# Three spans for the sort by rule, batch 0's queries and keys by head, its maxima in quarters, and filler products in TensorE's waits

## The chip, the cores and the metric

One core of a Trainium2 chip runs the whole program. The metric is the device time of one execution in microseconds (us). The profile calls the engines PE (TensorE), with PEld for its weight loads, DVE (VectorE), ACT (ScalarE), POOL (GpSimd) and SP (SyncE); SPq and ACTq are the DMA queues that SP and ACT feed.

## The reference, cut to what matters

There are 8 batches of 512 tokens, width 64, 100 rule matrices, 8 heads of 32, and 8 experts of 128.

```python
h = einsum('bsd,bsde->bse', base_embeddings[x], rule_transform[token_rules[x]])   # the token's own 64x64 rule
n = layernorm(h)
q, k = einsum('btd,hrd->bhtr', n, Q), einsum('bud,hrd->bhur', n, K)
attn = softmax(einsum('bhtr,bhur->bhtu', q, k) / sqrt(64), axis=-1)
h = h + einsum('bhtd,hde->bte', einsum('bhtu,bud->bhtd', attn, n), VO)
n = layernorm(h)
h = h + top2_softmax_mixture(relu(n @ W1 + b1) @ W2 + b2)       # 8 experts, the best 2 by n @ Wg + bg + bias
```

## The kernel before, in words

The tokens are 32 chunks of 128, four chunks (J = 4) to a batch. The program has two parts.

**The sort by rule.** To apply each token's own 64x64 rule as dense products, tokens are sorted by rule through DRAM. POOL gathers each chunk's table rows (`fetch`, L434), DVE reads the rule out of them (`look`, L649 on), writes a one-hot `oh`, and ranks tokens that share a rule; PE counts the one-hots (`count`, L902 and L903), DVE turns the counts into a row for each token (`starts`, `slots`), POOL scatters the embeddings to `emb_sorted` (`place`, L442), which ACT's queue has filled with zeros before (L530). Sorted tiles of 64 tokens are then loaded in groups of eight tiles (512 rows, `load_pair`, L333), transposed (`turn`, L933), multiplied by their rules (`apply`, L942, eight products), copied to `y_out`, stored to `y_sorted` (L338), and gathered back batch by batch into `hbuf` (`bring`, L450). The last tiles of a span hold second tiles of crowded rules, so their rule is read from `trow` by register loads (`columns`). The chunks are sorted in two spans: chunks 0 to 7 (batches 0 and 1; 15 groups) before any attention, and chunks 8 to 31 (batches 2 to 7; 19 groups), whose groups run between the attention products of steps (-1, 14) to (0, 5).

**Attention and experts.** Every engine walks the same steps (b, k), b from -2 to 8 and k from 0 to 15. "Step n" below is 16b + k, so step 0 is (0, 0) and step 32 is (2, 0). At a step with 0 <= n < 128 PE does two products for the exponentials (L1041, `ks` by `qs`, 97 rows: the 97th carries minus the row's maximum), then the two products of probabilities by values that belong to the step (L1069). Twelve steps ahead (LEAD = 12) it computes two score tiles (L1057), whose row maxima DVE takes (L849, one for each of 32 tiles of a batch, two PSUM banks in turn). After 16 tiles PE transposes the maxima (`mt`, L1018), ACT negates them (L611), SP writes them into row 96 of `qs` (`max_row`, L394). Further work is hung on the steps by `aux_at`, through a ring of two PSUM banks: the transposes of the normed rows (`xT`, L988), the projections to queries and keys (`proj`, L992, L993: two products each, copied by ACT at L606, the low part by DVE at L872), the sorted groups (`rT`, `rule`), the output and expert products. The projections of a batch are rearranged into the stacked rows of `qs` and `ks` by 24 DMAs (`stack`, six for each two heads; L385, L388; for batch 0 half of them through ACT's queue, L552).

What sets the order around the change: each engine runs its instructions in the order of the program. DVE does a layernorm in seven pieces spread over steps (`N_AT` says where it begins, L753 is its first instruction and waits for `hbuf`), ahead of that step's row maxima. POOL's queue holds gathers, scatters and the `bring` gathers in one written order. SP's queue holds stores, stacks and maximum rows in one written order: in the loop over b it issues `stack(b + 2, 0)`, `stack(b + 2, 1)` and behind them `max_row(b + 1, 0)`. The first of these waits for the last projection of batch b + 2, and PE's first product of batch b + 1 waits for the last one:

```python
if 0 <= b + 2 < B:
    stack(b + 2, 0)
    stack(b + 2, 1)
if 1 <= b and b + 1 < B:
    max_row(b + 1, 0)
```

## Time and profile before

| | us |
|---|---|
| median of 3 runs | 641.7 |
| lowest, highest | 639.86, 647.54 |
| the profiled execution | 642.54 |
| its span | 640.7 |

The mean granted TensorE clock was 0.916 of full speed. Busy over the span: PE 81%, DVE 64%, ACT 45%, POOL 37%. A busy share says how long an engine worked, not whether another waited for it; that is read from the starts of instructions and from what ended the idle time before them.

### The profile page before, as it was taken

What the parts mean: (1) busy time and instruction counts of PE and PEld (TensorE: products, weight loads), DVE (VectorE), ACT (ScalarE), POOL (GpSimd) and SP (SyncE); (2) the same over time, 40 slices, a digit from 0 to 9 for tenths busy, and PEclk for the clock granted to TensorE, in tenths of its full rate; (3) what the DMA queues carried; (4) which work ended last, traced back from release to release, by engine and by line L of the source; (5) the groups of instructions that cost most, each with busy time, mean ns of one, the idle gap of its engine ahead of it and who ended that gap; (6) DMA issues with size and microseconds to landing.
All of it is one profiled execution on the core that took longest, in us unless ns stands there. A gap on an engine that the chain in (4) does not pass through costs nothing.

```text
span 640.7 us, 9098 instructions
## 1 busy us (share of the span) xinstructions
PE 521.7 (81%) x2604; PEld 278.0 (43%) x2604; DVE 410.5 (64%) x970; ACT 285.6 (45%) x548; POOL 239.3 (37%) x395
## 2 busy tenths in 40 slices
PE   0189335997798969999999999999998999988480
PEld 0058312465553334455445445545543544437240
DVE  5636767732048839888599689868759748356530
ACT  0114110265465534556555655665554565652250
POOL 5774277432237402203232241322224224228414
PEclk9999755597899979999999999999999999997876
DMA  8736208342821624404404312320440000000000
GB/s 248 280 92 156 57 25 197 100 106 59 211 77 28 149 68 99 101 10 91 101 2 99 84 27 56 90 64 1 100 109 1 2 12 1 10 2 9 1 8 8
DMA packets 21774, 47.03 MB, mean 73 GB/s; under 512 B 6240, under 2 KB 11552, under 8 KB 21664
## 3 DMA queue, kind: packets, MB, share of 16 engines
q1 hardware_dynamic: 15392, 32.23, 21.1%
q0 software_dynamic: 4752, 8.20, 5.0%
q10 hardware_dynamic: 1584, 6.03, 2.8%
q8 instruction: 24, 0.39, 0.2%
q14 instruction: 22, 0.18, 0.1%
HBM read 9.97 MB, written 11.01 MB: 33 GB/s over the span
## 4 chain that ended last, share of the span: by engine, by line
PE 61%; DVE 16%; POOL 6%; issue 5%; DMA 4%; ACT 3%; SPq 2%; ACTq 0%; POOLq 0%; DVEq 0%
PE bank L1069 15%; PE bank L1057 11%; PE bank L1041 8%; PE bank L942 6%; PE bank L1027 5%; PE bank L1008 4%; DVE mx L849 4%; POOL ctxT L434 3%; PE bank L1002 2%; PE bank L1003 2%; DMA ks<-qk_l 2%; DVE r_sb L867 2%; POOL r_sb L503 2%; DVE ln_s L769 1%; PE bank L933 1%
## 5 line engine op out<-in xcount | busy, mean ns | idle before, releaser
L849 DVE TENSOR_REDUCE mx<-bank 128x1 f32<-128x512 f32 x256 | 170.7, 687 | 89.7 <-PE bank L1057 86.7
L503 POOL TENSOR_TENSOR r_sb<-r_sb 128x256 f32<-128x256 f32 (+2 forms) x192 | 99.7, 519 | 287.1 <-DVE r_sb L884 187.1
L560 ACT ACTIVATE prob<-bank 128x512 f32<-128x512 f32 x256 | 138.6, 595 | 52.4 <-PE bank L1041 51.9
L1069 PE MATMUL bank<-prob,xa 128*64 128x512 f32 x512 | 139.0, 621 | 0.0
L1057 PE MATMUL bank<-ks,qs 96*128 96x512 f32 x256 | 121.8, 484 | 12.5 <-DVE mx L849 11.2
L1057 PEld LDWEIGHTS bank<-ks,qs 96*128 96x128 f32 x256 | 50.8, 199 | 128.6 <-issue 107.1
L1041 PE MATMUL bank<-qs,ks 97*128 97x512 f32 x256 | 89.0, 429 | 0.7 <-DMA qs<-negm 0.4
L600 ACT ACTIVATE r_sb<-bank,stay 128x512 f32<-128x512 f32 x64 | 43.0, 687 | 67.5 <-PE bank L1003 67.4
L1041 PEld LDWEIGHTS bank<-qs,ks 97*128 97x128 f32 x256 | 43.6, 193 | 19.6 <-issue 13.0
L942 PE MATMUL bank<-r_sb,eT 128*64 128x64 f32 (+1 forms) x544 | 44.2, 243 | 2.8 <-ACT y_out L580 1.5
L1069 PEld LDWEIGHTS bank<-prob,xa 128*64 128x64 f32 x512 | 25.4, 135 | 44.5 <-issue 41.9
L942 PEld LDWEIGHTS bank<-r_sb,eT 128*64 128x64 f32 x544 | 39.4, 154 | 10.2 <-issue 4.8
L450 POOL DMA_INDIRECT hbuf<-y_sorted,pos x32 | 30.6, 958 | 28.0 <-DMA y_sorted<-y_out 18.8
L434 POOL DMA_INDIRECT ctxT<-in_table,ids x32 | 32.3, 1011 | 13.7 <-issue 9.4
L442 POOL DMA_INDIRECT emb_sorted<-ctxT,pos x32 | 32.6, 1020 | 10.1 <-issue 9.4
L1027 PEld LDWEIGHTS bank<-stay,ctxT 128*128 128x128 f32 x256 | 33.5, 196 | 6.4 <-issue 2.4
L1027 PE MATMUL bank<-stay,ctxT 128*128 128x128 f32 x256 | 35.2, 282 | 0.4 <-DVE r_sb L884 0.4
L884 DVE TENSOR_TENSOR r_sb<-bank,rsum 128x512 f32<-128x512 f32 x32 | 22.1, 690 | 20.1 <-PE bank L1027 19.9
L1008 PE MATMUL bank<-r_sb,stay 128*64 128x512 f32 x128 | 32.1, 610 | 2.5 <-ACT r_sb L600 2.5
L606 ACT CAST qk_h<-bank 128x512 fp32r<-128x512 f32 x32 | 18.4, 588 | 30.7 <-PE bank L993 24.0
L872 DVE TENSOR_TENSOR qk_l<-bank,qk_h 128x512 fp32r<-128x512 f32 x32 | 21.6, 687 | 16.0 <-ACT qk_h L606 16.0
L1002 PE MATMUL bank<-xs,w_h 128*128 128x512 f32 x64 | 30.7, 479 | 1.2 <-DVE r_sb L884 0.7
(137 smaller groups left out, 604.7 us busy)
## 6 DMA issues: line engine op xcount, KB each, us to landing
qs<-qk_h SPq DMA_DIRECT2D x64, 128.0 KB, 2.3
ks<-qk_h SPq DMA_DIRECT2D x56, 128.0 KB, 2.4
qs<-qk_l SPq DMA_DIRECT2D x32, 128.0 KB, 2.4
ks<-qk_l SPq DMA_DIRECT2D x28, 128.0 KB, 2.4
emb_sorted<-front ACTq DMA_DIRECT2D x4, 608.0 KB, 10.1
y_sorted<-y_out POOLq DMA_DIRECT2D x19, 128.0 KB, 2.3
e_in<-emb_sorted POOLq DMA_DIRECT2D x9, 256.0 KB, 3.2
emb_sorted<-front ACTq DMA_DIRECT2D x3, 640.0 KB, 9.4
```

The source lines that it names most:

```text
L434: nc.gpsimd.indirect_dma_start(etok[:, c, :], None, table, bass.IndirectOffsetOnAxis(ap=ids[:, 1, c:c + 1], axis=0)).then_inc(e_got[c // Q ...
L503: nc.gpsimd.tensor_tensor(a[:, at:at + width], src[:, 0:width], src[:, width:2 * width], ALU.add).then_inc(S["pool_chain"], 1)
L560: nc.scalar.activation(prob[:, step % NPROB, u % 2, :], bank[u % NST][:], ACT.Exp, scale=SC).then_inc(S["exp_done"], 1)
L600: nc.scalar.activation(hid[:, i, :], ring(a)[:], ACT.Relu, bias=b1_f[:, i:i + 1]).then_inc(S["relu_done"], 1)
L849: V.tensor_reduce(mx[:, u // 16, u % 16:u % 16 + 1], bank[3 + n % 2][:], AX.X, ALU.max).then_inc(S["mx_done"], 1)
L942: last = M(out_[0:TS, s * D:(s + 1) * D], eT[:, g % 2, col:col + TS], r_sb[:, at_:at_ + D] if isinstance(at_, int) else r_sb[:, bass.ds(at ...
L1002: M(out_[:], w1_h[:, i * HID:(i + 1) * HID], xs[:, 1, :], start=True, stop=False)
L1008: last = M(out_[64 * t:64 * t + 64, :], w2_f[:, 2 * i + t, :], hid[:, 2 * i + t, :], start=True, stop=True)
L1027: last = M(out_[:, pair * 128:(pair + 1) * 128], ctxT[:, b % 2, pair, i * 128:(i + 1) * 128], vo_blk[:, pair, :, :].rearrange("p t e -> p ...
L1041: M(bank[u % NST][:], ks[:, ub % 2, h, ut * 128:(ut + 1) * 128], qs[:, ub % 2, h, :], start=True, stop=True).then_inc(S["st_ps"], 1)
L1057: M(bank[3 + n % 2][:], qs[0:96, nb % 2, h, tt * 128:(tt + 1) * 128], ks[0:96, nb % 2, h, :], start=True, stop=True).then_inc(S["s_ps"], 1)
L1069: last = M(bank[5][64 * hh:64 * hh + 64, :], xa[:, b % XAR, ut, :], prob[:, (16 * b + k) % NPROB, hh, :], start=(ut == 0), stop=(ut == J - 1))
```

## The change

The sort has three spans: chunks 0 to 3 (batch 0, 14 groups), 4 to 11 (batches 1 and 2, 15 groups) and 12 to 31 (batches 3 to 7, 18 groups). The second span's groups run from the end of the first to step -1, the third's from step 11 to step 20. Batch 0 has no `proj` and no `stack`: each head's queries and keys come out of PE already in their stacked rows (weights with each column block three times, `wide`), and ACT and DVE write them into `qs` and `ks`. Batch 0's score tiles run at steps -5 to 3 and its maxima go out in four quarters (`mq`, `quarter_row`). Batch 1's score tiles start at step 8, four a step. The first projections, transposes and layernorms move. Products that nobody reads (`keep_busy`) are put into steps -12, -6 and -5 to -2.

```diff
-    FIRST = 2 * J
-    SPAN = ((0, FIRST), (FIRST, NC))
+    SPAN = ((0, J), (J, 3 * J), (3 * J, NC))
+    QUARTER = ((0, J), (J, 3 * J), (3 * J, 5 * J), (5 * J, 7 * J), (7 * J, NC))
...
-        R_AT = [(-1, 14), (-1, 15)] + [(0, g // 3) for g in range(18)]
+        RULE_AT = {1: [-32] * 8 + [-6, -5, -4, -3, -2, -2, -1, -1],
+                   2: [11 + g // 2 for g in range(NG[2] + 1)]}
+        HEAD_AT = [-6, -6, -5, -4, -2, -1, 0, 1]
+        QROW_AT = [-3, -1, 1, 4]
+        def pair_at(j):
+            if j < 8:
+                return -5 + j // 2
+            return max(j - LEAD, (j - 8) // 2 - 1 if j < 16 else 8 + (j - 16) // 2)
         def x_at(nb):
-            return {1: (0, 2), 2: (0, 13)}.get(nb, (nb - 2, XT))
+            return {0: (-2, 4), 1: (0, 5), 2: (0, 12), 3: (1, 11)}.get(nb, (nb - 2, XT))
         def proj_at(nb):
-            return {1: ((0, 2), (0, 2), (0, 3), (0, 3)), 2: ((0, 14), (0, 14), (0, 15), (0, 15))}.get(
-                nb, [(nb - 2, k) for k in PROJ])
+            return {0: (), 1: ((0, 5), (0, 6), (0, 6), (0, 7)), 2: ((0, 12), (0, 13), (0, 13), (0, 14)),
+                    3: ((1, 12), (1, 13), (1, 13), (1, 14))}.get(nb, [(nb - 2, k) for k in PROJ])
...
+            todo += [("head", 0, 2 * h + t) for h in range(H) if HEAD_AT[h] == at_ for t in range(2)]
+            todo += [("mq", 0, q) for q in range(4) if QROW_AT[q] == at_]
+            todo += [("count", 2, t) for t in range(2) if at_ == 0]
+            todo += [("row", 2, 0)] if at_ == 5 else []
...
-            fetch(range(FIRST + 10))
-            pool.wait_ge(S["zeroed_0"], 16 * 3)
-            place(0, range(FIRST))
-            fetch(range(FIRST + 10, NC))
+            fetch(range(16))
+            pool.wait_ge(S["zeroed_0"], 16 * 4)
+            place(0)
+            fetch(range(16, 20))
+            pool.wait_ge(S["zeroed_1"], 16 * 4)
+            place(1)
+            fetch(range(20, 26))
...
             bring(0, 0)
-            pool.wait_ge(S["zeroed_1"], 16 * 4)
-            place(1, range(FIRST, FIRST + 2 * QC))
+            fetch(range(26, NC))
             values(0)
-            place(1, range(FIRST + 2 * QC, NC))
...
+            bring(1, 1)
+            pool.wait_ge(S["zeroed_2"], 16 * 6)
+            place(2)
+            bring(1, 2)
+            values(1)
+            pool.wait_ge(S["scattered_2"], 16 * (NC - 3 * J))
...
-            N_AT = {1: (0, 0), 2: (0, 10), 3: (0, 14)}
+            N_AT = {1: (0, 2), 2: (0, 8), 3: (1, 7), 4: (1, 12)}
+            SPAN2_AT = {-3: 2, -2: 2, 1: 1, 2: 1, 3: 2, 4: 2}
...
+                if kind == "head":
+                    pe.wait_ge(S["xs_ready"], 1)
+                    h = i // 2
+                    o = 4 * (2 * (i % 2) + h % 2) + h // 2
+                    M(out_[0:96, :], wd_h[:, o].rearrange("p r n -> p (r n)"), xs[:, 0, :], start=True, stop=False)
+                    last = M(out_[0:96, :], wd_l[:, o].rearrange("p r n -> p (r n)"), xs[:, 0, :], start=False, stop=True)
+                    last.then_inc(S["hd_ps"], 1)
...
+                        if a in (("xT", 0, 0), ("head", 0, 3)):
+                            keep_busy(3)
...
+                    if -5 <= 16 * b + k <= -2:
+                        keep_busy(3)
```

`SPAN2_AT` gives the steps at which DVE does pieces of the third span's sorting (its last `look` at steps -3 and -2, its `slots` at 1 to 4). ACT fills the third span's `emb_sorted` with zeros, six DMAs of 384 KB, right behind the first span's groups (`clear(2)`).

The order of POOL's queue shows where the scatters stand. Before, around the first `bring` (`pos` holds the rows, `hbuf` is what layernorm reads):

```order
L434 DMA ctxT<-in_table,ids 128x68 x14
L464 MEMSET xa 128x768
L450 DMA hbuf<-y_sorted,pos 128x64 [waits y_out0_1,y_out0_0,y_out0_2,y_out0_3,xa_set]
L450 DMA hbuf<-y_sorted,pos 128x64 x3
L442 DMA emb_sorted<-ctxT,pos 9728x64 [waits pos_ok,zeroed_1]
L442 DMA emb_sorted<-ctxT,pos 9728x64 x7
```

In the changed kernel, the same queue from the first `bring` on:

```order
L507 DMA hbuf<-y_sorted,pos 128x64 [waits y_out0_0,y_out0_3,y_out0_1,y_out0_2,xa_set]
L507 DMA hbuf<-y_sorted,pos 128x64 x3
L492 DMA ctxT<-in_table,ids 128x68 x6
L515 COPY xa<-xn 128x4x63 [waits xn_ready]
L507 DMA hbuf<-y_sorted,pos 128x64 [waits y_out1_3,y_out1_0,y_out1_2,y_out1_1]
L507 DMA hbuf<-y_sorted,pos 128x64 x3
L499 DMA emb_sorted<-ctxT,pos 9216x64 [waits pos_ok,zeroed_2]
L499 DMA emb_sorted<-ctxT,pos 9216x64 x19
L507 DMA hbuf<-y_sorted,pos 128x64 x4
```

The six gathers of chunks 26 to 31 now stand behind batch 0's `bring`, and batch 2's `bring` (the last row) behind the 20 scatters of the third span.

DVE's queue shows who waits for that. Before, around batch 2's layernorm at step 10:

```order
L849 TENSOR_REDUCE mx<-bank 128x1 [waits mt_ps,s_ps]
L849 TENSOR_REDUCE mx<-bank 128x1 [waits s_ps] x11
L753 TENSOR_REDUCE ln_s<-hbuf 128x4 [waits y_loaded2]
L754 TENSOR_SCALAR ln_s<-ln_s 128x4 [waits dve_chain]
L756 TENSOR_TENSOR ln_c<-hbuf,ln_s 128x256 [waits dve_chain]
L849 TENSOR_REDUCE mx<-bank 128x1 [waits s_ps,dve_chain]
```

In the changed kernel, behind the first span's last group (`look` of chunks 20 to 27, then batch 0's layernorm):

```order
L729 CAST rule<-ctxT 128x8 [waits e_got3]
L702 TENSOR_SCALAR rule<-rule 128x8 [waits dve_chain]
L703 TENSOR_TENSOR rule<-rule 128x8 [waits dve_chain]
L704 TENSOR_SCALAR rule<-rule 128x8 [waits dve_chain]
L732 TENSOR_TENSOR oh<-cst,rule 128x800 [waits dve_chain]
L737 TENSOR_TENSOR same<-rule 128x8x16 [waits oh_ok]
L739 TENSOR_TENSOR same<-same,cst 128x8x8 [waits dve_chain]
L741 TENSOR_REDUCE rank<-same 128x8 [waits dve_chain]
L742 CAST rule_i<-rule 128x8 [waits dve_chain]
L852 TENSOR_REDUCE ln_s<-hbuf 128x4 [waits y_loaded0,dve_chain]
```

And there, around batch 2's layernorm at step 8:

```order
L994 TENSOR_TENSOR qk_l<-bank,qk_h 128x512 [waits qk_hi] x3
L852 TENSOR_REDUCE ln_s<-hbuf 128x4 [waits y_loaded2]
L853 TENSOR_SCALAR ln_s<-ln_s 128x4 [waits dve_chain]
L855 TENSOR_TENSOR ln_c<-hbuf,ln_s 128x256 [waits dve_chain]
L958 TENSOR_REDUCE mx<-bank 128x1 [waits mq_ps,s_ps,dve_chain]
```

Batch 0's layernorm now stands behind a wait for chunks 20 to 27, and the first row maximum of batch 1 (the last row) behind batch 2's layernorm.

## Rows read from the trace of the kernel before

**Rows 1.** The page, the chain that ended last: its share by engine.
```profile
PE 61%; DVE 16%; POOL 6%; issue 5%; DMA 4%; ACT 3%; SPq 2%; ACTq 0%; POOLq 0%; DVEq 0%
```

**Rows 2.** Windows by stage (length, busy of PE, PEld, DVE, ACT, POOL, granted clock, DMA share, GB/s).
```profile
0.00:43.67 43.67, 11.55 (x38) 6.49 (x39) 24.37 (x61) 3.14 (x5) 30.63 (x34) 1.00 0.66 211
43.67:70.41 26.74, 25.57 (x318) 21.59 (x318) 14.56 (x32) 11.03 (x30) 11.16 (x12) 0.94 0.55 138
70.41:87.72 17.31, 0.01 (x2) 0.03 (x1) 15.35 (x54) 0.00 (x0) 10.28 (x11) 0.57 0.16 37
87.72:126.00 38.28, 25.66 (x61) 12.94 (x61) 25.84 (x51) 5.75 (x12) 25.17 (x27) 0.50 0.53 129
126.00:183.09 57.09, 47.91 (x385) 32.45 (x384) 14.66 (x32) 31.94 (x71) 14.99 (x25) 0.90 0.48 121
183.09:261.50 78.41, 69.59 (x274) 31.93 (x273) 56.55 (x120) 37.98 (x73) 32.23 (x42) 0.96 0.35 82
261.50:640.70 379.20, 341.39 (x1534) 172.53 (x1532) 259.21 (x622) 195.79 (x358) 114.88 (x247) 0.96 0.17 40
```

**Rows 3.** PE's timeline (start us, us, engine, line, operation, idle before and its releaser).
```profile
32.97 9.48 PE L954 MATMUL bank<-cst 128*128 128x384 f32 x20 [3.32 <-POOL mark L445]
...
87.72 1.09 PE L988 MATMUL bank<-cst,xn 128*128 128x128 f32 x4 [17.30 <-DVE xn L778]
...
133.86 0.72 PE L1041 MATMUL bank<-qs,ks 97*128 97x512 f32 x2
...
141.10 0.73 PE L1041 MATMUL bank<-qs,ks 97*128 97x512 f32 x2
...
155.04 0.73 PE L1041 MATMUL bank<-qs,ks 97*128 97x512 f32 x2
...
164.95 0.73 PE L1041 MATMUL bank<-qs,ks 97*128 97x512 f32 x2
...
185.34 0.63 PE L1041 MATMUL bank<-qs,ks 97*128 97x512 f32 x2
...
187.49 0.63 PE L1041 MATMUL bank<-qs,ks 97*128 97x512 f32 x2
...
233.82 0.59 PE L1022 MATMUL bank<-cst,srow 8*128 8x8 f32 x4 [5.27 <-DVE qk_l L872]
```

**Rows 4.** POOL's timeline, same columns.
```profile
26.67 0.95 POOL L434 DMA_INDIRECT ctxT<-in_table,ids  x1 [0.30 <-issue]
...
38.75 0.97 POOL L442 DMA_INDIRECT emb_sorted<-ctxT,pos  x1 [0.30 <-issue]
...
74.38 0.95 POOL L450 DMA_INDIRECT hbuf<-y_sorted,pos  x1 [16.34 <-DMA y_sorted<-y_out]
...
184.07 0.61 POOL L338 DMA_DIRECT2D y_sorted<-y_out  x1 [0.47 <-ACT y_out L580]
```

**Rows 5.** DVE's timeline at the layernorms of batches 0 and 3.
```profile
82.21 0.42 DVE L753 TENSOR_REDUCE ln_s<-hbuf 128x4 f32<-128x256 f32 x1
...
193.41 0.42 DVE L753 TENSOR_REDUCE ln_s<-hbuf 128x4 f32<-128x256 f32 x1 [0.74 <-DMA hbuf<-y_sorted,pos]
```

**Rows 6.** SP's timeline: first stack of batch 0, then first and last stack of batch 3.
```profile
96.28 0.53 SPq L385 DMA_DIRECT2D qs<-qk_h  x1
...
243.78 0.51 SPq L385 DMA_DIRECT2D qs<-qk_h  x1
...
250.67 0.60 SPq L388 DMA_DIRECT2D ks<-qk_l  x1
```

**Rows 7.** The page's groups: xcount, busy us, mean ns, idle before.
```profile
L849 DVE TENSOR_REDUCE mx<-bank 128x1 f32<-128x512 f32 x256 | 170.7, 687 | 89.7 <-PE bank L1057 86.7
```

**Rows 8.** DMA issues: count, KB each, median us from issue to landing.
```profile
hbuf<-y_sorted,pos POOLq DMA_INDIRECT x32, 2.4
qs<-negm SPq DMA_DIRECT2D x16, 8.0 KB, 1.8
```

**Rows 9.** Window in which the clock is low during a stretch of groups (columns of rows 2).
```profile
150.00:155.00 5.00, 4.90 (x38) 3.91 (x36) 0.00 (x0) 2.63 (x6) 2.29 (x4) 0.54 0.34 90
```

More of the change, by code:

```diff
@@ L391, in max_row @@
             def max_row(b, half):
-                sp.wait_ge(S["negm_ready"], 2 * b + half + 1)
+                sp.wait_ge(S["negm_ready"], 2 * (b - 1) + half + 1)
                 sp.dma_start(qs[96:97, b % 2, 4 * half:4 * half + 4, :].rearrange("o h (t n) -> o (h t) n", n=128).bitcast(F32),
                              negm[:, half, :].bitcast(F32)).then_inc(S["m_in"], 16)
-                sp.wait_ge(S["m_in"], 32 * b + 16 * half + 16)
-            for b in range(-2, B + 1):
+                sp.wait_ge(S["m_in"], 32 * (b - 1) + 16 * half + 16)
+            sp.wait_ge(S["ones_ok"], 1)
+            ones_row(0)
+            quarter_row(0)
+            for g in range(late, BASE[2]):
+                sp.wait_ge(S["y_ok"], g + 1)
+                store_group(sp, g)
+                if g == late + 1:
+                    quarter_row(1)
+            quarter_row(2)
+            quarter_row(3)
+            sp.wait_ge(S["trow_ok"], 3)
+            sp.wait_ge(S["zeroed_2"], 16 * 6)
+            ones_row(1)
+            for g in range(4):
+                stack(1, g)
+            for b in range(B + 1):
                 if 0 <= b - 1 < B:
@@ L727, in _ @@
-            for hh in range(2):
-                r = slice(64 * hh, 64 * hh + 64)
-                V.tensor_tensor(vo_blk[r, :, hh, :], vo_blk[r, :, hh, :], vo_row0[r, :, :], ALU.subtract).then_inc(S["w_ok"], 1)
-            V.tensor_scalar(gi[:], ramp_f[:, 0:NE], 1000.0, None, ALU.add).then_inc(S["w_ok"], 1)
-            later = chain(look(1, 2), look(1, 3))
+            for i in range(2):
+                run(look(i, i))
+                starts(i, bank[4], bank[5])
+                run(slots(i))
+                tile_rules(i)
+                if i == 0:
+                    keep_row(0, bank[5])
@@ L733, in _ @@
+            later = chain(low_parts(), look(2, 2), look(2, 3), look(2, 4))
             for g in range(NG[0]):
@@ L736, in _ @@
                 V.tensor_copy(y_out[:, g % 4, :], bank[2 + g % 2][0:TS, :]).then_inc(S["y_ok"], 1)
-                if 5 <= g < 9 or g >= 11:
-                    next(later, None)
-            run(later)
-            starts(1)
-            slots(1, 1)
-            slots(1, 2)
+                if g == 2:
+                    keep_row(1, bank[5])
+                if g < 5 or g in (6, 8, 10, 12):
+                    next(later)
+            for _ in range(4):
+                next(later)
             def layernorm(b, done):
@@ L827, in _ @@
                 for k in range(16):
-                    if (b, k) == (-2, 9):
-                        slots(1, 3)
-                        tile_rules(1)
+                    if 16 * b + k in SPAN2_AT:
+                        for _ in range(SPAN2_AT[16 * b + k]):
+                            next(later, None)
                     if k == 0 and 0 <= b - 2 < B - 2:
@@ L834, in _ @@
                     norms += [layernorm(nb, "xn_ready") for nb in range(1, B) if N_AT.get(nb, (nb - 3, 8)) == (b, k)]
-                    for _ in range((4 if k < 3 else 2) if b == 0 else 1):
+                    for _ in range(2 if b == 0 or b == 1 and k < 14 else 1):
                         while norms and next(norms[0], norms) is norms:
@@ L954, in _ @@
                 M(bank[6][:, 0:384], ident, cst[:, 0:384], start=True, stop=True)
+            for g in range(NG[0] - 2, NG[0]):
+                columns(g)
             for g in range(NG[0] + 1):
+                if g == 4:
+                    rule_row(1, bank[5])
                 if g < NG[0]:
-                    columns(g)
+                    if g not in tile_at:
+                        columns(g)
                     if g >= 2:
@@ L979, in aux @@
                 drained(pe, a)
+                if kind == "head":
+                    pe.wait_ge(S["xs_ready"], 1)
[4 more added lines that the diff above has]
+                    last.then_inc(S["hd_ps"], 1)
+                if kind == "mq":
+                    pe.wait_ge(S["mx_done"], 8 * (i + 1))
+                    nc.tensor.transpose(out_[0:2 * J, 0:128], mx[:, i // 2, i % 2 * 2 * J:(i % 2 + 1) * 2 * J], ident).then_inc(S["mq_ps"], 1)
+                if kind == "count":
+                    pe.wait_ge(S["oh_ok"], len(QUARTER))
+                    for c in range(NC - 3 * J):
+                        last = M(out_[:, 0:NR], ones_bf[:] if i else before[:], oh[:, c, :], start=c == 0, stop=c == NC - 3 * J - 1)
+                    if i:
+                        last.then_inc(S["ranked"], 1)
+                if kind == "row":
+                    rule_row(2, out_)
                 if kind == "rT":
```

378 lines of the change are left out of this document (227 added, 151 removed).

## The prediction

> **What bounds the kernel now.** I read the chain that ended last first: PE has 61% of it and DVE 16% [rows 1]. The windows by stage then show that PE is not one bound all along [rows 2]. From 261.50 us, the start of step 32, PE is busy 341.4 of 379.2 us at 0.96 of full clock: there PE is the bound, and the change leaves this stretch alone. All it can win or lose lies ahead, in 261.5 us with five stages: the first sort to 43.67, the groups of span 0 to 70.41, a wait in which PE does nothing for 17.3 us (the timeline puts 17.30 us in front of the first `xT`, [rows 3]), batch 0's projections and first score tiles (38.3 us, PE busy 25.7 of it at clock 0.50), and steps 0 to 31. So the question is when step 32 starts. All sums are made on the span of the profiled execution, 640.7 us; the execution took 642.54, which is 0.8 above the median of 641.7.
>
> **The first sort and span 0.** Sixteen gathers instead of 18 stand ahead of the scatters. POOL's next gather starts at 26.67 and its eighth scatter at 38.75, nine issues of 1.3 us later [rows 4]. Four scatters now begin at about 26.7 and the last has landed by 32.7, against 40.9: 8.2 us earlier. But the filler products that bridge to the first group wait for a mark behind the third scatter (now the second); they start at 32.97 and last 9.48 [rows 3]. The mark comes 4 us earlier, at 29.0, so they end at 38.6, and the first `turn` starts at 39.5 instead of 43.67. The groups took 26.7 us for 15 [rows 2], 1.7 with everything in a group; I take 1.4 off for the one that is gone and 2.9 for counts of later chunks that leave this stretch (estimates, from PE's busy time there over the 15 groups), and add 0.6 for the register loads: 23.0, so 62.5, and 63.2 with the last copy. Before, the first `bring` came at 74.38, 3.3 us after the last copy [rows 4]; now 66.5, and 2 more because `clear(2)` writes 2.36 MB in just this time: 68.5. (If zeros don't slow it: 66.5.)
>
> **Batch 0's layernorm.** DVE read `hbuf` at 82.21, 5.5 us ahead of `xT` at 87.72 [rows 3, 5]. By the order, `look` of chunks 20 to 27 stands ahead of it now, and chunks 26 and 27 are gathered only behind the four gathers of `bring`. Six issues of 1.27 from 68.5 give 76.1, 2.4 to land [rows 8] 78.5, the `look` 3.0, the layernorm 5.4: `xT` at 87.0. The 8.2 us won in front are gone. Were this wait hidden, `xT` would come at 77. Eight of span 1's groups run meanwhile in PE's former 17.3 us of nothing, and cost nothing.
>
> **From `xT` to step 0.** It took 38.3 us [rows 2]. What goes: the wait between the first stack DMA at 96.28 and the first score tile at 103.15, 6.9 us [rows 6], and four of 24 score tiles ahead of step 0, 2.5. What comes: seven groups of span 1 at 1.7 to 2.6 us each, 12 at the lower price (it follows below); 24 head products before step 0 instead of 16, 5; and what the filler products take where no wait hides them, 1 (18 at 9.48/20 = 0.47 us are 8.5 in all, the upper end). Sum 38.3 - 9.4 + 18 = 47: step 0 starts at 134.0, 8 us later than before. The fillers are meant to keep the clock up. At half clock over steps -5 to -2 the head and score products would cost about 15 us more; at full clock the stretch can fall to 31, which is the lower end.
>
> **Wait A, batch 2's rows.** The third span's rows (`pos`) are ready only in step 4. DVE must first do 12 maxima at 0.69 [rows 7], four head lows at 0.69, the rest of the sort's pieces (about 7.6: DVE was busy 15.35 us in the 17.3 us ahead of `xT`, 5.4 of it layernorm, [rows 2]) and batch 1's layernorm 5.4: 24, and 2 of waits for PE. So `pos` at 134 + 26 = 160. If DVE alone set it, from the first head at 89.4, 44 us of its work would give 133.5, the lower bound. Behind it POOL issues 20 scatters and then batch 2's `bring`: 24 issues of 1.3 and 2.4 to land are 33 us, so 193. DVE would have come to batch 2's layernorm, at step 8, at about 172. It is stuck there for 21 us, and behind it stand batch 1's first row maxima, so PE is stuck too as soon as both score banks are full. Before, this layernorm waited for a `bring` that had been done since long, because the second span's scatters stood far ahead.
>
> **Steps 8 to 20.** Steps 8 to 10 are DVE's: twelve maxima 8.2 and a layernorm 5.4, 13.6: 206.5. Then 18 groups at two a step. The price of a group: a step with three took 7.24 (133.86 to 141.10), one with none 2.15 (185.34 to 187.49), so 1.70; with register loads and a lower clock a step took 9.91 (155.04 to 164.95), so 2.59 [rows 3]. Twelve at 1.70 and six at 2.59 are 36, ten plain steps 21.5, batch 2's `xT` and projections and the row work 7.5: 65, so 271.5. Bounds: 18 at 1.70 (-5) and all at 2.59 (+11).
>
> **Wait B, batch 3's rows.** The last group now ends 2 to 3 steps ahead of batch 3's layernorm. Before, the last store was issued at 184.07 and that layernorm began at 193.41 [rows 4, 5], 9.3 us later, with nothing urgent behind it. Now 271.5 + 9.4 = 281, the row maxima are behind it again, and PE resumes at 283 instead of 278. Steps 24 to 30 took about 20 and get batch 3's projections, 5 more: 308.
>
> **Wait C, batch 2's maximum row.** The projections of batch 3 move from steps 21 to 25 to steps 28 to 30. The wait they met is gone: 5.27 us at 233.82 [rows 3], and about 4 of half clock behind it; this is inside the comparison, since I count up from step 8. But SP's queue issues twelve stack DMAs that wait for the last projection, and behind them the maximum row without which step 32 can't start. The twelve took from 243.78 to 251.3, 7.5 [rows 6], then 0.5 to issue and 1.8 to land [rows 8]; with the two copies ahead of them and a step of work beside it, PE waits 10.5, and does step 31 partly at half clock, 4.5. Before, the same queue was through by 251.3, 10 us before step 32. So step 32 at 308 + 15 = 323 instead of 261.5: 61.5 us later. 642.5 + 61.5 = 704, and 703 against the median.
>
> **Two rules of the Trainium skill.** The window 150 to 155 has PE busy 4.90 of 5 us at clock 0.54 [rows 9], behind a pause; so work behind a pause runs at the lower level (1.2 GHz) for some time. "TensorE: Matmul & The Clock Gate", section "HAM oscillation — how this bites in real kernels", says that an engine which stops between groups of matmuls for DMA falls back and starts the next group cold. By that rule the new waits A, B and C each cost a cold restart, and the fillers of steps -5 to -2 may not hold the clock between DVE's pieces; that is the third rival. "DMA: Bandwidth & Descriptors", section "Issuing engines are not separate DMA queues", says that all issuers share the same 16 DMA engines. By that rule ACT's zeros slow the stores and gathers of batch 0; the trace shows twelve such stack DMAs take 14 us from 96.28 with a full queue, against 7.5 from 243.78 [rows 6]. Without it the sum would be 2 us less.
>
> **The rivals.**
> 1. Faster. The mechanism is that POOL and DVE run ahead of PE: the `look` and wait A are hidden, `xT` is at 77.2, and PE's own work at full clock sets the pace. Then 77.2 + 2.4 + 31 gives step 0 at 110.6, 23 for steps 0 to 7 and 98 for steps 8 to 31: step 32 at 231.6, 30 us earlier, 612 us. It decides from `pos` at 105 or earlier. For it: PE has 17.3 us of nothing and 12.6 of 38.3 idle at half clock before. Against it: DVE's own work puts `pos` at 133.5 at best, 33 us of POOL follow, 166.5, and about 98 us of PE work remain, 264.5: the wait would have to be hidden by work that the order doesn't hold. I give it, with all that lies between it and -2%, 0.07.
> 2. Within 2%. `xT` comes 10 us earlier and DVE runs so far ahead that A, B and most of C go (-21 - 4 - 12): 704 - 47 = 657, and with the groups at 1.70 (-5) 652, the edge. 0.07.
> 3. The clock stays at half in steps -5 to -2: + 15, so 718. 0.15, on the forecast's side.
> 4. The forecast, with one of its waits smaller by what the others hide: the waits are in a row, and what makes one later can shorten the next. 0.71.
>
> **How the numbers follow.** The likeliest is 703. Its own range is 675 to 720: down by zeros that don't slow (2), a stretch to step 0 shorter by 8, a wait C half as long (7) and cheaper groups (5); up by rival 3. The range of 8 in 10 reaches lower, towards rival 2, because DVE's lower bound for `pos` would take 26 us away: 660 to 722. Over 2% slower is above 654.5, 2% being about what a measurement of this kernel can tell from no change: slower 0.86, same 0.07, faster 0.07.
>
> **What would show it.** Right: `xT` near 87 with a `look` right ahead of the layernorm; batch 2's layernorm waiting about 20 us for `hbuf`, with PE idle behind it; the same at batch 3's for a few us; step 32's first product released by the DMA of the maximum row after some 10 us; the stretch from there 379 us as before. Wrong: `pos` of the third span below 140, or a `bring` of batch 2 that lands before DVE reaches step 8; step 0 before 120; or no wait in front of step 32. Any two of these would bring the time to within 2% or below.

## The result and the profile after

The changed kernel took 708.56 us (median of 10 runs, 699.42 to 710.9), the kernel before 642.21 (10 runs, 639.21 to 647.54): ratio 1.0975, 95% interval 1.0918 to 1.1031. The profiled execution took 700.35, its span is 698.6 us. The changed kernel's executions lie around 700 or around 709, the profile is one of the first, and the ratio leaves out those more than 1.5% above the fastest of their kernel, which is why it is not 708.56 / 642.21 = 1.1033. Forecast were 703 us and a range of 660 to 722.

A word on counting, since several sums depend on it. PE issues its pairs of products for the exponentials one step ahead, so pair n + 1 opens the program's step n. The 126.00 and the 261.50 of the prediction are the starts of pairs 1 and 33. All comparisons below go by pairs, counted from 0; before, pair 0 came at 121.67.

The windows of the changed kernel, cut at the same events as [rows 2]: first `turn`, last rules of the first span (nearly), `xT`, pair 1, pair 7, pair 33, end (length, busy of PE, PEld, DVE, ACT, POOL, clock, DMA share, GB/s):

```profile
0.00:36.66 36.66, 10.59 (x47) 6.52 (x48) 25.43 (x78) 4.52 (x6) 25.18 (x29) 1.00 0.77 243
36.66:61.00 24.34, 22.02 (x263) 18.05 (x261) 16.04 (x31) 10.30 (x28) 18.55 (x15) 1.00 0.62 177
61.00:86.10 25.10, 11.94 (x125) 9.78 (x125) 7.42 (x27) 9.45 (x23) 9.55 (x10) 0.80 0.58 175
86.10:127.85 41.75, 34.32 (x231) 25.68 (x231) 22.54 (x41) 18.32 (x39) 0.39 (x1) 0.96 0.11 24
127.85:162.68 34.83, 23.77 (x108) 10.27 (x106) 26.30 (x64) 10.88 (x22) 9.24 (x10) 0.83 0.07 17
162.68:318.33 155.65, 109.25 (x606) 58.47 (x606) 62.97 (x128) 61.98 (x130) 55.79 (x77) 0.84 0.36 92
318.33:698.60 380.27, 341.53 (x1534) 172.44 (x1532) 260.83 (x623) 195.62 (x358) 121.96 (x252) 0.95 0.17 41
```

The last row answers to the last of [rows 2], 379.20 us with the same 1534 matmuls: 1.1 us of the 57.9 are lost there, the other 56.8 ahead of pair 33. Up to there PE was busy 180.3 us before (the sum of six rows) and 211.9 now, and idle 81.2 before and 106.4 now. So 31.6 us of the loss are more busy time and 25.2 more waiting. The groups of PE in the changed kernel up to 318.33 (the shapes, the count, then busy us, mean ns and idle time before them):

```profile
L1065 PE MATMUL bank<-r_sb,eT 128*64 128x64 f32 (+1 forms) x752 | 55.2, 229 | 12.1 <-ACT eT L638 5.9 <-ACT y_out L643 3.0 <-DVE qk_l L994 2.4
L1215 PE MATMUL bank<-ks,qs 96*128 96x512 f32 x88 | 41.9, 502 | 29.1 <-DVE mx L958 21.9 <-DMA ks<-qk_l 7.0
L1226 PE MATMUL bank<-prob,xa 128*64 128x512 f32 x128 | 41.9, 738 | 0.0
L1056 PE MATMUL bank<-cst,e_in 128*128 128x128 f32 x94 | 20.0, 300 | 7.3 <-DVE qs L967 3.3 <-issue 1.8 <-DVE ks L967 1.1
L1181 PE MATMUL bank<-cst 128*128 128x256 f32 x36 | 10.0, 419 | 0.0
```

And the same of the kernel before, up to 261.50:

```profile
L942 PE MATMUL bank<-r_sb,eT 128*64 128x64 f32 (+1 forms) x544 | 44.2, 243 | 2.8 <-ACT y_out L580 1.5 <-ACT eT L543 0.6 <-ACT negm L611 0.2
L1069 PE MATMUL bank<-prob,xa 128*64 128x512 f32 x128 | 35.4, 632 | 0.0
L933 PE MATMUL bank<-cst,e_in 128*128 128x128 f32 x68 | 15.8, 321 | 6.1 <-issue 3.0 <-DVE qk_l L872 1.9 <-DMA e_in<-emb_sorted 1.2
```

The 13 more groups cost 11.0 us in rule products and 4.2 in turns. The fillers are 10.0 (36 rows: each call shows as two). The products of probabilities are 128 in both, and take 6.5 us more, because more of them run at the lower clock: of 32 groups of four, 7 took about 1.98 us instead of 1.08, and only 1 did before. The rest about cancels: batch 0's heads and the projections take 23.9 us instead of the 15.5 of the projections before, the score tiles 4.1 less.

The three waits of the prediction are all there. DVE's and PE's timelines of the changed kernel (start us, us, engine, line, operation, idle before and its releaser), at batch 0's `look` and layernorm, `xT`, then wait A:

```profile
77.74 0.41 DVE L729 CAST rule<-ctxT 128x8 f32<-128x8 int32 x1 [18.94 <-DMA ctxT<-in_table,ids]
80.94 0.42 DVE L852 TENSOR_REDUCE ln_s<-hbuf 128x4 f32<-128x256 f32 x1
154.80 0.18 DVE L785 TENSOR_TENSOR pos<-slot_i 128x20 int32<-128x20 int32 x1
188.15 0.42 DVE L852 TENSOR_REDUCE ln_s<-hbuf 128x4 f32<-128x256 f32 x1 [18.25 <-DMA hbuf<-y_sorted,pos]
273.92 0.42 DVE L852 TENSOR_REDUCE ln_s<-hbuf 128x4 f32<-128x256 f32 x1 [4.88 <-DMA hbuf<-y_sorted,pos]
```

```profile
86.10 1.11 PE L1135 MATMUL bank<-cst,xn 128*128 128x128 f32 x4 [7.67 <-DVE xn L877]
176.03 0.79 PE L1215 MATMUL bank<-ks,qs 96*128 96x512 f32 x1 [7.00 <-DMA ks<-qk_l]
190.11 1.36 PE L1215 MATMUL bank<-ks,qs 96*128 96x512 f32 x2 [10.65 <-DVE mx L958]
275.88 0.77 PE L1215 MATMUL bank<-ks,qs 96*128 96x512 f32 x1 [4.68 <-DVE mx L958]
314.33 1.22 PE L1198 MATMUL bank<-qs,ks 97*128 97x512 f32 x2 [11.35 <-DMA qs<-negm]
```

DVE waits 18.25 us in front of batch 2's layernorm, 33.35 us after `pos`: that is 20 scatters, four gathers and a landing. PE's row reads this as "10.65 from a maximum", since it waits for what stands behind the layernorm; who looks at PE alone would blame DVE's speed. Wait B is the 4.88, wait C the 11.35, released by the maximum row. SP's queue shows why it is late:

```profile
303.58 0.51 SPq L427 DMA_DIRECT2D qs<-qk_h  x1
...
310.48 0.59 SPq L430 DMA_DIRECT2D ks<-qk_l  x1
311.11 0.87 SPq L436 DMA_DIRECT2D qs<-negm  x1
```

Where the two kernels stand to each other, by the start of pairs: -1.4 us at pair 0 (120.29 against 121.67), -20.4 at pair 7, because no groups lie in steps 0 to 5, -19.1 at pair 9, +1.6 at pair 10 (wait A), +39.5 at pair 21 (the third span's groups), +31.3 at pair 25 (the wait of 5.27 us is gone), +40.1 at pair 30 (wait B, batch 3's projections), +56.8 at pair 33 (wait C).

### The profile page after: what moved, and what is told of

It reads as the page before. It is cut to its first block, busy times and chain, and to the rows that moved or that the text cites. A ratio compares the mean times of both kernels' runs of the same rounds, so it can differ in the third digit from the quotient of the medians.

```text
span 698.6 us, 9823 instructions
## 1 busy us (share of the span) xinstructions
PE 553.4 (79%) x2906; PEld 301.2 (43%) x2906; DVE 421.5 (60%) x991; ACT 311.0 (45%) x603; POOL 240.7 (34%) x393
## 4 chain that ended last, share of the span: by engine, by line
PE 60%; DVE 16%; POOL 8%; issue 6%; DMA 5%; ACT 3%; SPq 1%; POOLq 0%; DVEq 0%
PE bank L1226 15%; PE bank L1215 10%; PE bank L1198 7%; PE bank L1065 6%; PE bank L1174 4%; PE bank L1155 4%; DVE mx L958 4%; POOL emb_sorted L499 3%; PE bank L1149 2%; PE bank L1150 2%; POOL ctxT L492 2%; DVE r_sb L989 2%; POOL r_sb L564 2%; DMA y_sorted<-y_out 1%; POOL hbuf L507 1%
## 5 line engine op out<-in xcount | busy, mean ns | idle before, releaser
L1226 PE MATMUL bank<-prob,xa 128*64 128x512 f32 x512 | 145.4, 648 | 0.0
L1215 PE MATMUL bank<-ks,qs 96*128 96x512 f32 x256 | 117.8, 469 | 34.5 <-DVE mx L958 27.1
L1215 PEld LDWEIGHTS bank<-ks,qs 96*128 96x128 f32 x256 | 48.8, 193 | 146.5 <-issue 117.6
L1065 PE MATMUL bank<-r_sb,eT 128*64 128x64 f32 (+1 forms) x752 | 55.2, 229 | 12.1 <-ACT eT L638 5.9
L1065 PEld LDWEIGHTS bank<-r_sb,eT 128*64 128x64 f32 x752 | 48.9, 141 | 21.6 <-ACT eT L638 6.5
L499 POOL DMA_INDIRECT emb_sorted<-ctxT,pos x32 | 34.5, 1078 | 29.2 <-DVE pos L785 19.9
L492 POOL DMA_INDIRECT ctxT<-in_table,ids x32 | 33.3, 1041 | 13.6 <-issue 9.1
L638 ACT COPY eT<-bank 64x256 f32<-64x256 f32 x66 | 24.2, 367 | 18.1 <-PE bank L1056 10.1
L369 POOL DMA_DIRECT2D y_sorted<-y_out x18 | 11.0, 610 | 60.7 <-ACT y_out L643 60.5
```

What stands on the lines that cost most here:

```text
L492: nc.gpsimd.indirect_dma_start(etok_0[:, c, :] if c < J else etok_late[:, c - J, :], None, table, bass.IndirectOffsetOnAxis(ap=ids[:, 1, c ...
L499: nc.gpsimd.indirect_dma_start(emb_sorted[i], bass.IndirectOffsetOnAxis(ap=pos[:, c:c + 1], axis=0), etok_0[:, c, 0:D] if c < J else etok_ ...
L1065: last = M(out_[0:TS, s * D:(s + 1) * D], eT[:, g % 2, col:col + TS], r_sb[:, at_:at_ + D] if isinstance(at_, int) else r_sb[:, bass.ds(at ...
L1215: M(bank[3 + n % 2][:], qs[0:96, nb % 2, h, tt * 128:(tt + 1) * 128], ks[0:96, nb % 2, h, :], start=True, stop=True).then_inc(S["s_ps"], 1)
L1226: last = M(bank[5][64 * hh:64 * hh + 64, :], xa[:, b % XAR, ut, :], prob[:, (16 * b + k) % NPROB, hh, :], start=(ut == 0), stop=(ut == J - 1))
```

## The experiments

The first four take one thing each out of the changed kernel. They and the later ones were measured beside the kernel before, on other chips than the result, so the ratio to it is given where there is one (1.0975 for the changed kernel). Pairs are read from the profile of each run; the changed kernel's own are 120.29 (pair 0), 191.27 (10), 314.33 (32), 318.33 (33) and 363.51 (48).

**Batch 2's gathers first.**

```diff
             bring(1, 1)
+            bring(1, 2)
             pool.wait_ge(S["zeroed_2"], 16 * 6)
             place(2)
-            bring(1, 2)
```

> The changed kernel with batch 2's four gathers issued ahead of the third span's 20 scatters (wait A's cause taken away, nothing else). My theory: DVE reaches batch 2's layernorm at 169.9 us and no longer waits 18.25 us. PE then meets what stood hidden behind that wait: batch 1's stack DMAs (it waited for them to 176.0) and the first loads of the third span's tiles, which can't be issued before the last scatter has landed (about 182.6, first group about 187 instead of 199). So the first product pair of step 11 at about 183 to 186 instead of 196.6, and the whole 10 to 13 us less: about 688 to 692 in the mode of the profiled run (700.35). Rival 1: the whole 18 us comes back, 682. Rival 2: DVE's or PE's own work sets this stretch and the wait only moves: less than 4 us.

Measured: 691.07 us (4 runs, 690.62 to 700.32), ratio 1.0834 (1.0747 to 1.0921). In its trace DVE begins batch 2's layernorm at 170.57 with no wait, pair 10 comes at 181.66 (9.6 earlier), pair 48 9.3 earlier. PE's wait that was hidden:

```profile
176.79 0.79 PE L1215 MATMUL bank<-ks,qs 96*128 96x512 f32 x1 [7.01 <-DMA ks<-qk_l]
```

So half of wait A's 18.25 us comes back, and where the other half stood PE now waits for batch 1's stacks. My theory held in its order; in size it falls just short: pair 11 at 186.95 where 183 to 186 was expected, and 9.3 to 9.6 us where 10 to 13 was.

**Batch 2's maximum row first.**

```diff
+                if b == 1:
+                    max_row(2, 0)
                 if 0 <= b + 2 < B:
                     stack(b + 2, 0)
                     stack(b + 2, 1)
-                if 1 <= b and b + 1 < B:
+                if 2 <= b and b + 1 < B:
                     max_row(b + 1, 0)
```

> The changed kernel with batch 2's maximum row ahead of batch 3's first two stacks in SP's queue (wait C's cause). My theory: PE's wait of 11.35 us in front of the product pair of step 32 (299.25 to 314.33) goes, the clock stays up behind it, and pairs 32 and 33 come 12 to 14 us earlier; the whole 12 to 13 us less, about 688 in the mode of 700.35. Rival: batch 3's stacks, now 2 us later, are then waited for at the score tiles four steps on, and less than 4 us stay.

Measured: 692.44 us (4 runs, 689.53 to 695.48), ratio 1.0807 (1.0747 to 1.0866). In its trace SP issues the row at 298.87, the wait is gone, pair 33 comes at 307.00 (11.3 earlier), but pair 48 only 8.0 earlier: batch 3's stacks now begin at 305.56 instead of 303.58, and PE waits for maxima (1.10 us in front of 308.74) and for a projection's copy (1.53 in front of 327.52), which it did not do at these places in the changed kernel. The wait was as I said, and a third of the gain went to others.

**The gathers of chunks 26 and 27 first.** `fetch(range(20, 28))` ahead of the first `bring`, `fetch(range(28, NC))` behind it.

> The changed kernel with the gathers of chunks 26 and 27 ahead of batch 0's bring, so that the look ahead of batch 0's layernorm can be done early. My theory: xT comes at about 80 instead of 86.1, and everything to step 10 moves with it: 5 to 6 us less in the whole, about 695 in the mode of 700.35. Rival 1: another wait (span 1's stores, DVE's pieces) takes its place by step 10 and nothing is left, 700. Rival 2: the two extra gathers push batch 0's bring back by 2.5 us, 3 us less.

Measured: 702.35 us (5 runs, 696.44 to 704.97), ratio 1.097 (1.0925 to 1.1015). `xT` comes at 80.42 (5.7 earlier), pair 0 at 115.07 (5.2), pair 10 at 187.77 (3.5), pair 48 at 359.49 (4.0). In this trace the `look` began at 65.25 already, and DVE waited for `hbuf` instead:

```profile
65.25 0.17 DVE L729 CAST rule<-ctxT 128x8 f32<-128x8 int32 x1 [7.12 <-DMA ctxT<-in_table,ids]
75.25 0.42 DVE L852 TENSOR_REDUCE ln_s<-hbuf 128x4 f32<-128x256 f32 x1 [7.07 <-DMA hbuf<-y_sorted,pos]
```

So the wait was real; 1.9 us of it are lost again between pairs 0 and 5, which took 31.7 us at clock 0.78 against 29.8 at 0.94. The gain shows in the trace alone: the ratio, 1.097, is no other than the changed kernel's.

**No fillers.** Both `keep_busy` calls out.

> The changed kernel without the filler products (the 18 that nobody reads, in steps -12 and -6 to -2). Left out: only products whose result nobody reads. The prediction priced the stretch from xT to the first exponential product at 47 us, and it took 34.2 at clock 0.95. Theory 1 (the fillers hold the clock): the clock of this stretch falls to 0.5 to 0.7 and it takes 8 to 15 us longer. Theory 2 (the seven rule groups between the heads hold it, the fillers only take time): the clock stays over 0.85, the stretch is 0 to 3 us shorter. I hold theory 2 somewhat likelier.

Measured: 709.39 us (median of 4 runs: 701.87, 703.84, 714.94 and 715.63), too wide a spread to show a few us; profiled 703.84. From `xT` to pair 0 the stretch is 36.4 us at clock 0.78, against 34.2 at 0.95. So the fillers do hold the clock, as theory 1 said, but it is worth 2 us here (pair 48 comes 2.0 later), as neither said. The groups and heads alone give 0.78.

Then the three edits together:

> The changed kernel with the three edits of the earlier runs together (batch 2's bring first, batch 2's maximum row first, gathers of chunks 26 and 27 first). Alone they moved the first product pair of step 48 by 9.3, 8.0 and 4.0 us. My theory: the waits stand one behind the other at different places, so the gains add up: about 21 us, 677 to 680 in the mode of 700.35. Rival (they cover for each other, or SP's and POOL's queues meet again): 12 us or less, 688 or more. In both cases it stays over 2% slower than the kernel before, because PE was busy 211.9 us up to pair 33 instead of 180.3, and this part of the loss doesn't hang on the waits.

Measured: 676.19 us (4 runs, 672.36 to 677.02), 1.050 of the kernel before (1.0424 to 1.0576). Pair 48 comes 23.8 us earlier than in the changed kernel, where the three alone gave 9.3, 8.0 and 4.0: they add up, 21.3 and 2.5 more. And the kernel is still 5% slower than before with all of wait C, half of A and the `look` out of the way.

**Three groups a step** (`11 + g // 3` instead of `11 + g // 2`, on top of the three edits):

> The kernel with the three edits, and the third span's groups at three a step from step 11 (to step 17) instead of two. My theory: batch 3's rows are then there before DVE reaches its layernorm at step 23, so wait B (DVE 4.9 us, PE 4.7 us) goes: 4 to 6 us less than with the three edits alone, about 673. Rival: the groups are paced by their loads or by ACT's copies at three a step, and the time only moves from wait B into steps 11 to 17: less than 2 us.

Measured: 677.13 us (4 runs, 670.39 to 684.42), against 676.19; the ratios are 1.0499 and 1.05. Batch 3's layernorm begins at 259.23 with no wait, and with two a step it began at 259.45, behind a wait of 4.84 us. From pair 12 to pair 18 the kernel now takes 55.0 us (188.85 to 243.80), against 42.1 (186.83 to 228.90) with two a step; but these six steps hold all 18 groups instead of 12. Up to pair 22, with all 18 in both, it is 64.9 against 62.1, and PE is busy for 53.68 us in both. So what the groups cost only stands earlier, and 2.7 us more are waited. In the trace these are waits for ACT's copy of a group, and waits whose releaser the profile doesn't show (`issue`):

```profile
223.21 1.15 PE L1067 MATMUL bank<-r_sb,eT 128*64 128x64 f32 x16 [0.30 <-ACT y_out L645]
225.03 1.15 PE L1067 MATMUL bank<-r_sb,eT 128*64 128x64 f32 x16 [0.30 <-ACT y_out L645]
231.60 0.66 PE L1058 MATMUL bank<-cst,e_in 128*128 128x128 f32 x2 [1.79 <-issue]
```

Those first two groups' products stand 1.8 us apart for 1.15 + 0.44 of work. The rival was right: the time moved from wait B into the steps before it, and wait B's 4.7 us can't be had by this pace.

**What the added work costs, by leaving it out.** Two kernels do one of eight rule products in some groups and leave the other seven out (so later batches are not computed in full); all else stays. First the seven groups of steps -6 to -1:

```diff
-                for s in range(GT):
+                for s in range(GT - 1, GT) if BASE[1] + 8 <= g < BASE[2] else range(GT):
```

> The changed kernel where the seven groups of span 1 in steps -6 to -1 do one of their eight rule products each (LEFT OUT: the other 49, so batches 1 and 2 are not computed from all their tokens; turns, copies, loads and waits stay). 49 products of 0.14 us are 7 us of PE. Theory 1 (PE's own work sets this stretch at full clock): pair 0 comes 5 to 8 us earlier than 120.29, unless the clock falls. Theory 2 (DVE's maxima and head lows set it, the groups lie in waits): 2 us or less.

Measured: 700.28 us (one run; the changed kernel's profiled one 700.35). Pair 0 at 118.91 (1.4 earlier), pair 3 at 142.71 (0.3 earlier), pair 21 0.2 earlier. In this trace PE is 2.6 us ahead by 116.03; then the six filler rows in front of pair 0 take 2.76 us instead of 1.46, and the first products of probabilities 1.98 instead of 1.08, at half clock. By pair 3 nothing is left: part of the gain was taken by the clock, the rest by DVE's pace (no run parts the two). Then the 18 groups of the third span (`g >= BASE[2]` in the same place):

> The changed kernel where the 18 groups of the third span (steps 11 to 20) do one of their eight rule products each (LEFT OUT: the other 126, so batches 3 to 7 are computed from incomplete rows; turns, register loads, copies, loads, stores and waits stay). The earlier run took 49 products out of steps -6 to -1, and from pair 3 on nothing was left of it. A group's products took 1.15 us, one product 0.33, so 18 times 0.82 are 14.8 us. Theory 1 (here PE's own work is the bound, so the added and moved groups cost their full time): from pair 11 to pair 21 the stretch takes 48 to 51 us instead of 63.4, and pair 32 comes 12 to 15 us before 314.33. Theory 2 (register loads, ACT's copies or the loads of the tiles pace the groups): less than 6 us.

Measured: 708.26 us (one run). From pair 11 to pair 21 it takes 63.1 us, against 63.4. The windows of that stretch, first the changed kernel, then this one:

```profile
196.57:259.98 63.41, 53.25 (x407) 32.68 (x405) 22.57 (x42) 36.74 (x81) 13.70 (x22) 0.97 0.40 103
```

```profile
200.62:263.72 63.10, 49.23 (x168) 22.05 (x167) 22.59 (x41) 36.45 (x80) 13.41 (x22) 0.79 0.40 103
```

239 matmuls fewer, and PE is busy for only 4 us less, because the clock fell from 0.97 to 0.79. Where it stayed up, a step took 4.3 us (pairs 17 to 18, 240.47 to 244.79), against 5.45 at the same place with all products: 1.1 us shorter, not 1.6, since PE waited 0.58 us for an `eT` copy there. So theory 1 fell as a forecast of the time, and theory 2 as its cause: what eats the gain is in good part the clock, which here pays for what one takes out of PE. "TensorE: Matmul & The Clock Gate" in the Trainium skill, section "HAM oscillation — how this bites in real kernels", says that an engine which stops between groups of matmuls to wait for a DMA starts the next group cold, and this trace agrees only in part. Here the clock fell behind waits of at most 2.14 us, most of them for copies, and such waits stand in the changed kernel too (up to 1.50 us, 10.0 in all against 13.9) while its clock stayed at 0.97; so the stops alone don't explain it, the work between them has become less as well. How much of the third span's cost is the groups' work and how much the chain turn, copy, product, copy remains open.

**Parts of the change in the kernel before.** Fillers first, many (six calls at each place):

> The kernel BEFORE with filler products added in the stretch from batch 0's xT to step -2 (six behind xT, behind each of the four projections of batch 0 and in each of steps -12 to -2). Nothing is left out. Before, this stretch took 38.3 us with a clock of 0.50. Theory 1: the half clock is what makes it long; the fillers lift the clock over 0.8 and the stretch gets 3 to 8 us shorter, about 636. Theory 2: DMAs (24 stacks) and DVE set it; the clock rises but the stretch stays within 1.5 us of 38.3, or gets longer by what the fillers take (102 calls at about 0.55 to 1 us each stand partly in front of work).

Measured: 666.78 us (4 runs, 665.81 to 667.19), ratio 1.0367 (1.0299 to 1.0435). The clock rose as meant (0.92 from `xT` to pair 0), and the stretch became 58.5 us instead of 34.0, longer by what the fillers take, as theory 2 had it. Its PE timeline repeats this pattern, step after step:

```profile
119.32 0.82 PE L1062 MATMUL bank<-ks,qs 96*128 96x512 f32 x2
119.98 2.75 PE L1034 MATMUL bank<-cst 128*128 128x256 f32 x12
122.38 0.81 PE L1062 MATMUL bank<-ks,qs 96*128 96x512 f32 x2
```

3.06 us a step, of which the fillers take 2.4 to themselves; before, a step took 1.64 at half clock, with a wait of 0.28. A product that nobody reads cost its time here less the wait that it stood in. Next the later projections of batch 3 (`3: (1, 6)` in `x_at`, `3: ((1, 7), (1, 8), (1, 9), (1, 10))` in `proj_at`):

> The kernel BEFORE with batch 3's xT and projections two steps later (xT at (1, 6), projections at (1, 7) to (1, 10) instead of (1, 4) to (1, 8)): the one part of the change that took a wait of PE away (5.27 us in front of 233.82) by itself. My theory: the wait goes with the half clock behind it, and the twelve stack DMAs still end before batch 2's maximum row is ready: 5 to 8 us less, about 634. Rival: the maximum row now stands behind stacks that wait for the last projection, as wait C in the changed kernel, and 3 us or less stay.

Measured: 640.65 us (10 runs), ratio 1.0007 (0.9982 to 1.0031). The 5.27 us of [rows 3] are gone and this stands a little further on:

```profile
229.34 1.22 PE L1042 MATMUL bank<-qs,ks 97*128 97x512 f32 x2 [4.62 <-DMA qs<-negm]
```

Against the kernel before, the trace is 3.2 us ahead at pair 20 already, ahead of the edit, 5.0 at pair 25 and 3.75 at pair 33: half a us is left of it. Batch 1's second maximum row stood behind six stack DMAs all along; SP issued it at 227.32 here and at 230.59 before, and adding the 2.0 us that it took here it was there by 232.6, 1.2 ahead of the projection (233.82). So SP's rows ahead of the stacks (`max_row(1, 1)` ahead of `stack(2, 3)`, `max_row(2, 0)` ahead of `stack(3, 0)`):

> The kernel BEFORE with batch 3's projections two steps later (as in the earlier run) and, in SP's queue, batch 1's second maximum row ahead of batch 2's last stack and batch 2's first ahead of batch 3's stacks. In the earlier run the 5.27 us in front of the projection went and 4.62 us in front of pair 24 took their place, released by a maximum row at 227.32 behind six stack DMAs. My theory: with the rows first, pair 24 comes at about 228 less the run's own shift instead of 234.3 and the whole is 4 to 7 us less (about 635). Rival: the next thing in the row is as late (stack 3 of batch 2, which batch 3's projection copies have to wait for), and 2 us or less stay.

Measured: 641.94 us (12 runs), ratio 0.9999 (0.9976 to 1.0022). Pair 24 comes at 224.23 instead of 234.34, 5.6 us of that won since pair 20, and pair 26 waits:

```profile
232.53 0.47 PE L1046 MATMUL bank<-qs,ks 97*128 97x512 f32 x1 [2.57 <-ACT prob L565]
234.01 0.76 PE L1062 MATMUL bank<-ks,qs 96*128 96x512 f32 x1 [1.02 <-DVE mx L854]
```

The trace fits the rival: the exponential stands on ACT behind a copy of the projection into `qk_h`, which has to wait until batch 2's last stack has read it. ACT's row:

```profile
231.30 0.59 ACT L611 CAST qk_h<-bank 128x512 fp32r<-128x512 f32 x1 [4.46 <-DMA ks<-qk_l]
```

At pair 33 the trace is 4.3 us ahead of the kernel before, as at pair 20 (4.5). Three causes stood in one place; taking the first out, or the first two, was worth nothing. The third was not taken out. Last, on top of this, one filler call at each place instead of six:

> The last kernel with one filler call (two product rows, 0.48 us at full clock) behind batch 0's xT and each of its projections and in each of steps -12 to -2, a sixth of what the earlier run put there. That run showed the clock up (0.86 from 87.72 to 126, before 0.50) but each step at 3.06 us, of which 2.75 were the fillers, against 1.9 before. Theory 1: one call fits into PE's waits for DVE's maxima (1.29 for two), the clock stays over 0.7, and pair 0 comes 2 to 5 us earlier. Theory 2: too few to hold the clock at 2.4 GHz, and they only add: 0 to 5 us later.

Measured: 638.35 us (12 runs, 633.47 to 639.86), ratio 0.9929 (0.9902 to 0.9956), where the same kernel without fillers had 0.9999 on the same chip. The window from 87.72 to 126 has clock 0.83, before 0.50:

```profile
87.72:126.00 38.28, 28.20 (x106) 17.38 (x107) 24.88 (x50) 7.28 (x16) 25.12 (x28) 0.83 0.55 133
```

Yet from `xT` (87.75) to pair 0 (120.82) it took 33.1 us, against 33.7 without fillers and 34.0 before; theory 1's 2 to 5 us did not come, though a step with its filler took 1.35 us once the clock was up, against 1.64. In the profiles this version is 0.8 us behind the one without fillers at pair 0, 1.1 ahead at pair 1, 0.8 ahead at pair 24 and 5.4 ahead at pair 33. Most of it comes at pairs 24 to 33, where its clock was 1.00 (223 to 251 us) and the other's 0.88, though no filler stands there. So how much of the 0.7% the fillers make directly I can't say. This is the fastest of the versions tried, 0.7% below the kernel before: clear of noise by its interval, and less than the 2% that count as faster.

## Why the prediction was right

The forecast held with its sign and its size: 703 against 708.56, and on its own basis 704 against the profiled 700.35. Term by term, in pairs:

- First sort and span 0. `turn` at 39.5 forecast, 36.66 measured; the first `bring` at 68.5, and it came at 68.39, but not by my way, and that the two agree is luck. The last copy of the span ended at 58.8 where 63.2 was forecast, 4.4 earlier, and from it to `bring` it took 9.6 us, against 3.2 before (71.18 to 74.38, [rows 4]) and the 5.3 of the forecast, so 4.3 more than forecast. The last stores were on SP's queue by 61.7, and the gathers waited for them until 68.39, while ACT's six zero DMAs (55.84 to 63.65 to issue) moved 2.36 MB. I gave the zeros 2 us of delay; if they are the cause of all of it, they cost 6.4. That is the timing of one trace and was not tried without the zeros; it agrees with the rule that all issuers share the DMA engines (the Trainium skill, "DMA: Bandwidth & Descriptors", section "Issuing engines are not separate DMA queues"). SP's and POOL's rows:

```profile
57.95 3.74 SPq L369 DMA_DIRECT2D y_sorted<-y_out  x2
```

```profile
68.39 0.96 POOL L507 DMA_INDIRECT hbuf<-y_sorted,pos  x1 [9.03 <-DMA y_sorted<-y_out]
```

- `look`, layernorm and `xT` at 78.5, 81.5 and 87.0; measured 77.74, 80.94 and 86.10. The cause is shown by the run that moved two gathers (`xT` at 80.42).
- From `xT` to pair 1: 47 forecast, 41.75 measured, the largest miss of a term, and the step of the prediction that was mis-sized. I had carried the old 38.3 us with its half clock (0.50) along and added to it at full price; the clock was 0.96. It stayed above the 31 that I gave for full clock. The run without fillers puts 2 us of this on them; that the rest is the groups and heads that fill PE is argued, as no run took them out.
- Pair 1 to `pos`: 26, measured 26.95.
- `pos` to batch 2's layernorm: 33, measured 33.35; DVE's wait 21, measured 18.25. What I had missed is the 7.0 us wait for batch 1's stacks beneath it, so half of wait A could not be had by itself. What I wrote of the kernel before is wrong: its batch 2's layernorm did not find its `bring` done since long. The row at 193.41 in [rows 5] is this layernorm, at step 10, with a wait of 0.74 us for gathers that POOL issued from 187.15 on; batch 3's came at 204.97 without a wait. So the new order made a wait of 0.74 us into one of 18.25. POOL's row of the kernel before:

```profile
187.15 1.01 POOL L450 DMA_INDIRECT hbuf<-y_sorted,pos  x1 [2.48 <-DMA y_sorted<-y_out]
```

- From there to step 11's opening pair 12: 13.6, measured 12.93 (to 201.08). Steps 11 to 20: 65, measured 62.3 (pairs 12 to 22). I priced them by PE's groups; the run that left the products out stayed at 63.1, so that the size was right doesn't show that the cause was.
- Wait B: 9.4 forecast from the last group to the layernorm, 10.5 measured (263.40 to 273.92). The price was right though its row was batch 2's: from the last store's issue to the first layernorm behind it it took 9.3 us before and 9.5 now (264.38 to 273.92). From that layernorm to wait C 27 forecast, 29.1 measured. Wait C: 10.5 forecast, 11.35 measured, and with the slow step behind it 15.0 against 15.35 (302.98 to 318.33). Both by the order as read.
- The rest, 379.2 forecast, 380.3 measured.

The terms came out short by 9.4 us (`xT` 0.9, the stretch to pair 1 5.25, steps 8 to 10 0.6, steps 11 to 20 2.7) and long by 4.7 (`pos` 0.95, batch 2's rows 0.35, batch 3's rows 1.0, the way from there to wait C 2.1, wait C 0.35). So pair 33 came at 318.33 instead of 323, and half of what was off cancelled: that the whole is so near is in part luck.

The rivals. That POOL and DVE run ahead of PE (faster) would have needed `pos` at 105; it came at 154.80. The one within 2% needed waits A, B and C gone: with C, half of A and the `look` gone the kernel is at 676, not at 657, so that rival was priced too well by about 20 us: beneath A lay another wait, and taking B out by pace gained nothing. The clock in steps -5 to -2 stayed up; without the fillers the cost was 2 us, not 15.

## What to carry to other kernels

- Read a queue's written order for who stands behind the longest burst: here four gathers behind 20 scatters, and one 8 KB row behind twelve stacks. Each cost PE its full length less what else was late at that place, and taking a wait out shows the next one; the gain is the distance to that.
- Splitting a preparatory stage to start sooner pays for the start only if the later parts still come in time: this change was 1.4 us ahead at pair 0, 19 ahead at pair 9 and 39 behind at pair 21.
- Filler products cost their time less the wait that they stand in: six calls a step, 2.4 us each step against a wait of 0.28, lost 3.7%. One call a step stood in a kernel that was 0.7% faster, but most of that gain lay where no filler stands.
